# Carries and reciprocals of the late attention columns done inside the attention fix-up, two operations a pair

**Profiler page.** How to read it: one execution, slowest core, us unless ns; L and a number is a source line. 1 busy time by engine, 2 the same in 40 slices (tenths; PEclk the granted TensorE clock), 3 DMA queues, 4 the chain that set the end, 5 groups by cost and what they waited for, 6 DMA issues and landing times.

```text
span 1569.0 us, 34719 instructions
## 1 busy us (share of the span) xinstructions
PE 1200.4 (77%) x9184; PEld 1074.3 (68%) x9184; DVE 1328.5 (85%) x5156; ACT 1215.4 (77%) x4231; POOL 1036.6 (66%) x1182
## 2 busy tenths in 40 slices
PE   1998889988988885078888887778888868676760
PEld 0888888888888884067778776666666657665660
DVE  2888899999999998989999996999999978666661
ACT  0899999999999997059999998999999983222220
POOL 2666666666666661036666666888888865777776
PEclk9999999999999998589999998999999999889895
DMA  5999999999999996935555556999999953333321
GB/s 177 302 331 326 328 316 334 327 321 320 324 323 323 318 323 228 322 119 178 184 181 177 177 177 228 303 281 294 288 289 289 288 191 94 93 96 96 95 84 37
DMA packets 210148, 372.00 MB, mean 237 GB/s; under 512 B 36740, under 2 KB 67821, under 8 KB 208935
## 3 DMA queue, kind: packets, MB, share of 16 engines
q1 hardware_dynamic: 120822, 200.48, 41.0%
q10 hardware_dynamic: 57771, 108.12, 18.5%
q0 software_dynamic: 31360, 61.17, 13.1%
HBM read 231.39 MB, written 161.37 MB: 250 GB/s over the span
## 4 chain that ended last, share of the span: by engine, by line
DVE 49%; ACT 19%; issue 12%; POOL 12%; DMA 3%; PE 3%; DVEq 1%; SPq 1%; POOLq 0%; ACTq 0%
POOL out_z L514 12%; DVE stats L980 11%; DVE hpre L1086 7%; DVE hpre L1226 6%; ACT hout L724 6%; ACT scan_buf L724 6%; DVE scan_buf L1190 4%; DVE val L1032 3%; ACT big L752 2%; DVE big L1216 2%; DVE own L1173 2%; DVE val L1162 1%; DMA out_z<-hout 1%; DVE hout L990 1%; DVE nb L985 1%
## 5 line engine op out<-in xcount | busy, mean ns | idle before, releaser
L980 DVE BATCH_NORM_STATS2 stats<-hpre 128x6 f32<-128x256 f32 x882 | 334.1, 419 | 1.8
L724 ACT ACTIVATE hout<-hpre,nb,rs 128x128 f32<-128x128 f32 x686 | 292.3, 480 | 3.9 <-DVE hout L990 3.2
L466 POOL DMA_INDIRECT ring_a<-in_x,gidx x196 | 184.9, 943 | 165.8 <-PE pt L556 136.5
L724 ACT ACTIVATE scan_buf<-hpre,nb,rs 128x128 f32<-128x128 f32 x686 | 292.0, 481 | 2.5 <-DVE scan_buf L990 1.8
L1086 DVE SCALAR_TENSOR_TENSOR hpre<-pd,beta,xg 128x128 f32<-128x128 f32 x784 | 221.2, 344 | 29.0 <-DVE beta L1079 1.0
L565 PE MATMUL pd<-w_sx,scan_buf 128*128 128x129 f32 x1568 | 229.2, 275 | 0.0
L469 POOL DMA_INDIRECT ring_b<-in_x,gidx x196 | 186.0, 949 | 60.6 <-issue 60.6
L499 POOL DMA_INDIRECT big<-h_tab,gidx x196 | 193.3, 986 | 36.5 <-POOL big L505 29.9
L619 PEld LDWEIGHTS pk<-w_sb,scan_buf 128*128 128x128 f32 x1568 | 208.7, 194 | 6.9
L565 PEld LDWEIGHTS pd<-w_sx,scan_buf 128*128 128x128 f32 x1568 | 206.9, 191 | 2.8
L619 PE MATMUL pk<-w_sb,scan_buf 128*128 128x128 f32 x1568 | 207.7, 276 | 0.0
(11 more groups left out here) (208 smaller groups left out, 3468.1 us busy)
## 6 DMA issues: line engine op xcount, KB each, us to landing
xg<-in_x SPq DMA_DIRECT2D x196, 256.0 KB
scan_buf<-in_xT SPq DMA_DIRECT2D x196, 256.0 KB
val<-h_tab SPq DMA_DIRECT2D x139, 256.0 KB, 4.9
h_tab<-hout ACTq DMA_DIRECT2D x98, 256.0 KB
h_tab<-scan_buf ACTq DMA_DIRECT2D x98, 256.0 KB
out_z<-hout ACTq DMA_DIRECT2D x98, 256.0 KB
out_z<-scan_buf ACTq DMA_DIRECT2D x98, 256.0 KB
h_two<-h_tab SPq DMA_DIRECT2D x57, 256.0 KB, 8.1
```

Of the source, the lines that this page charges most:

```text
L466: gp.indirect_dma_start(out=ring_a[:, u, :], out_offset=None, in_=x[:, :], in_offset=bass.IndirectOffsetOnAxis(ap=gidx[:, k, 0:1], axis=0))\
L724: ins = act.activation(hout[ju][:, i * D:(i + 1) * D], hpre[:, ju, i * D:(i + 1) * D], ACT.Identity, bias=nb_of(ju, i), scale=rs_of(ju, i))
L980: ins = dve.bn_stats(stats[:, ju, i, :, :].rearrange("p j s -> p (j s)"), two)
```

**Timings so far.**

| what | value |
|---|---|
| median of 3 runs | 1569.07 us (1565.54 to 1570.52) |
| profiled execution | 1570.6 us, span 1569.0 us |
| granted TensorE clock, mean | 0.947 |
| DVE busy over the span | 1328.5 us (85%) |
| ACT busy over the span | 1215.4 us (77%) |
| PE busy over the span | 1200.4 us (77%) |
| POOL busy over the span | 1036.6 us (66%) |

**Task.**

```python
xm = x @ W_n2m
e = edge_attr @ W_edge
q, k, v = (xm @ W_q + b_q), (xm @ W_k + b_k), (xm @ W_v + b_v)      # 4 heads of 16
ee = e @ W_e
alpha = sum(q[dst] * (k[src] + ee), -1) / sqrt(16)
alpha = segment_softmax(alpha, dst)            # exp(alpha - max) / sum over the edges of a node
out = segment_sum((v[src] + ee) * alpha, dst)
x_r = xm @ W_skip + b_skip
beta = sigmoid([out, x_r, out - x_r] @ W_beta)
x1 = layernorm(x + (beta * x_r + (1 - beta) * out) @ W_m2n)
x2 = layernorm(x1 + relu(x1 @ w1 + segment_sum((x1 @ w2)[src] * edge_weight, dst) + b))
```

**Change tried.**

`alpha` and `val` are cut at column TH = 98. Ahead of b1 the carry is added to both halves of `alpha` (8 operations of 98 columns for 4 of 196), and only the first half is inverted and gets the carries of `val`. The second half is done at the end of steps 0 to 35 of b1, in `late_piece`: two rows of `val` in each of the first 32 steps, the inversion of one head in each of the next 4. The exponentials of the second half (`late`) go to the space of `mloc_b`, because b1 writes over `cexp`. From column pair 49 on, the products wait for the last piece.

```diff
+    TH = T // 2
-        mloc = [own[:, 0:2 * (T + 1)].rearrange("p (h t) -> p h t", h=2), sb("mloc_b", [P, 2, T + 1])[:, :, :]]
+        mloc_b = sb("mloc_b", [P, 2 * (T + 1)])
+        mloc = [own[:, 0:2 * (T + 1)].rearrange("p (h t) -> p h t", h=2), mloc_b[:, :].rearrange("p (h t) -> p h t", h=2)]
+        late = mloc_b[:, 0:H * TH].rearrange("p (h t) -> p h t", h=H)
...
-            act.activation(cexp[:, :, :], cexp[:, :, :], ACT.Exp).then_inc(S["sc_act"], 1)
+            act.activation(late, cexp[:, :, TH:T], ACT.Exp)
+            act.activation(cexp[:, :, 0:TH], cexp[:, :, 0:TH], ACT.Exp).then_inc(S["sc_act"], 1)
...
-            for h in range(H):
-                ins = dve.scalar_tensor_tensor(out=alpha[:, h, :], in0=cexp[:, h, :], scalar=carn[:, DM + h:DM + h + 1],
-                                               in1=alpha[:, h, :], op0=ALU.mult, op1=ALU.add)
+            for first, factor in ((0, cexp), (TH, late)):
+                for h in range(H):
+                    some = alpha[:, h, first:first + TH]
+                    ins = dve.scalar_tensor_tensor(out=some, in0=factor[:, h, 0:TH],
+                                                   scalar=carn[:, DM + h:DM + h + 1], in1=some,
+                                                   op0=ALU.mult, op1=ALU.add)
             link(ins)
-            dve.reciprocal(alpha[:, :, :], alpha[:, :, :])
-            for h in range(H):
-                for c in range(C):
-                    ins = dve.scalar_tensor_tensor(out=val[:, h, c, :], in0=cexp[:, h, :],
-                                                   scalar=carn[:, h * C + c:h * C + c + 1], in1=val[:, h, c, :],
-                                                   op0=ALU.mult, op1=ALU.add)
+
+            def add_carry(first, factor, i):
+                some = val[:, i // C, i % C, first:first + TH]
+                return dve.scalar_tensor_tensor(out=some, in0=factor[:, i // C, 0:TH], scalar=carn[:, i:i + 1], in1=some,
+                                                op0=ALU.mult, op1=ALU.add)
+
+            def late_piece(s):
+                if s < H * C // 2:
+                    add_carry(TH, late, 2 * s)
+                    piece_done(add_carry(TH, late, 2 * s + 1))
+                elif s < H * C // 2 + H:
+                    part_d = alpha[:, s - H * C // 2, TH:T]
+                    piece_done(dve.reciprocal(part_d, part_d))
+
+            dve.reciprocal(alpha[:, :, 0:TH], alpha[:, :, 0:TH])
+            for i in range(H * C):
+                ins = add_carry(0, cexp, i)
             ins.then_inc(S["sc"], 1)
             dve.wait_ge(S["sc"], 6)
...
             def b1_gather_o(k):
                 if k > 1:
                     dve.wait_ge(S["t_b1"], k - 1)
+                if k >= TH // 2:
+                    last_piece()
...
                     if g >= 3:
                         d2_rows(g - 3)
+                late_piece(s)
```

**Outcome.** The edit cost 0.71% of the run time.

| | before | after |
|---|---|---|
| median of 12 runs each | 1569.42 us | 1581.36 us (1578.07 to 1584.19) |
| profiled execution, span | 1569.0 us | 1577.8 us |
| granted TensorE clock, mean | 0.947 | 0.946 |
| DVE busy | 1328.5 us | 1337.8 us |
| ACT busy | 1215.4 us | 1216.9 us |

The ratio is 1.0071, 95% interval [1.0053, 1.0088]: the change costs 11 us, 8 to 14.

What follows compares the result with a forecast made beforehand. The prediction took VectorE (DVE) as the limit of a step: pieces in the fix-up cost 13.8 us, the earlier start gains 4.6 us, net 9.2 us slower, so 1578.3 us, range 1570.5 to 1584 us.

Steps and rivals of the forecast that it cites:

- VectorE as the limit of a step: In the fix-up: VectorE, busy 18.46 us of 20 with short gaps, leads the chain of waits and limits a step.
- Had ScalarE set the step: In the fix-up, the other side: pieces cost 3 us in VectorE's slack, all 8.6 us arrives, 1563.5 us; chance of faster 0.08.
- What hides the pieces: In the fix-up: of 17.3 us of pieces, early waits hide some 1.5 us and small gaps perhaps 2 us, leaving 13.8.
- How much of the head start arrives: At the fix-up's start: VectorE is free 8.6 us earlier, but TensorE waits for the first h_two loads; about 4.6 us gained.
- the group could not be there before 675 us: First group loaded from h_two: loads issued at 671.89 us, some 3 us allowed for landing, so hardly there before 675 us.
- The shift is carried to the end: Behind the fix-up: the net 9.2 us stays to the end, because scatters, gathers and the rest of d2 follow it.

**Why the prediction was right.**

The kernel became 11 us slower (ratio 1.0071, interval [1.0053, 1.0088]; 1569.4 to 1581.4 us). The forecast was 1578.3 us, 9.2 us slower. Its sign, its mechanism and most of its size were right; one term of its sum was too kind by some 2 us. Times below that are counted from the first copy start at the first of the 57 copies that SyncE makes before the fix-up, because the stage before it ends at a different time in each execution.

**The main cause.** VectorE sets every step of the attention fix-up, and the change puts into 36 of its steps work that costs nearly its full length there, while only half of the head start won for it arrives. With the work on the second half of the columns left out altogether, the fix-up took 262.0 us from its sixth to its last product; with it, 278.0 us; in the kernel before, 262.4 us. So the late pieces cost 15.6 to 16.0 us. Against that stand 4.2 us that the earlier start was worth at the sixth product. The net at the last product, by the traces of the two kernels, is 15.6 - 4.2 = 11.4 us. With both halves done ahead of the fix-up and nothing moved, the last product came 8.1 us late: most of the loss is the cutting, and the move adds 3.3 us.

**The moved work had become larger.** The forecast put a carry over 98 columns at 0.23 us where one over 196 takes 0.332 us. The trace of the changed kernel has 14.79 us for 64, 0.231 each. So a carry cut in two takes 0.13 us longer in all. The kernel with both halves ahead of the fix-up took 1.0054 of the time before [1.0019, 1.0088], its first product 8.8 us late. The slope between the two sizes is (332 - 231) / 98 = 1.03 ns a column, and what is left at 98 columns, by a straight line through these two sizes, is some 0.13 us, more than half of the operation. The Trainium skill (VectorE: DVE Perf Modes, section "The TRN2 errata — SBUF-src ops pay a fixed extra latency per instruction") says that the latency of SBUF, where these tiles lie, shows between instructions, so that one large tile pays it once and many small tiles pay it each. The trace agrees in kind, with the 0.13 us a cut. From the Trainium skill's row for VectorE on that page, 58 cycles plus one a column at 0.96 GHz, comes an estimate of 0.163 us at 98 columns. The plain subtractions of that size follow each other after 0.17 us, but these carries after 0.231 us, and the measurement decides.

**VectorE as the limit of a step: held.** By busy time ScalarE looked the fuller engine, 19.09 us of 20 against 18.46. With the pieces it fell to 16.68 us and VectorE rose to 18.73; the mean step, by the starts of the products, grew from 2.85 us ((945.4 - 683.0) / 92) to 3.35 us ((783.9 - 700.2) / 25). ScalarE's busy time a step hardly changed, 2.72 us before (19.09 / 20 of 2.85) and 2.79 us with the pieces: its share fell because the step had become longer. Had ScalarE set the step, the pieces would have cost nearly nothing; leaving them out gave 16.0 us back.

**What hides the pieces: the step that was mis-sized.** The forecast let the waits at the start hide 1.5 us and the small gaps of VectorE 2 us more, so that 17.3 us of pieces would cost 13.8. The first two pairs of late carries, 0.9 us, did run in early waits of VectorE. Behind the sixth product, 30 pairs of carries at 0.46 us and four inversions at 0.67 us make 16.5 us and cost 15.6 to 16.0. The gaps hid nearly nothing: they were 1.54 us in 20 before and 1.27 us in 20 after, which for steps of 2.85 and 3.35 us is 0.22 and 0.21 us a step. They lie between an operation and the next one that reads its result, and a piece at the end of the step doesn't fill them. So 17.4 us of pieces cost 15.6 to 16.0 us; 1.4 to 1.8 us were hidden where the forecast had 3.5. This is most of the 2.2 us between the 9.2 us forecast and the 11.4 us seen at the last product; the other 0.4 us is the start, worth 4.2 us for the 4.6 forecast.

**How much of the head start arrives: held.** VectorE was free 8.5 us earlier, forecast 8.6. The forecast cut this to 4.6 us, because TensorE works in order and its first group of the second layer is loaded only when 57 copies are through. It was so: VectorE had formed the fourth product at 667.64 us, and TensorE transposed it at 677.88 us, behind the group that it turned at 673.96 us. TensorE did wait 3.14 us for that load; counted from the first copy it turned the group 5.1 us earlier than before, and VectorE's sixth product, the first that waits behind that turn, was 4.2 us earlier. With the first four loads issued early, the changed kernel lost that wait, its sixth product came 5.0 us sooner still, and it took 1.0031 of the time before [1.0002, 1.0061]. The kernel before with the same early loads stayed at 0.9997 [0.9967, 1.0027], so the loads bind only once VectorE is early. That the group could not be there before 675 us was half a microsecond too late: that is 52.3 us after the first copy of the kernel before, and the changed kernel began on it 51.8 us after its own.

**The shift is carried to the end: held.** 11.4 us at the last product were still 10.9 us at the first scatter of the last stage, and 9.3 us at the end of the two traces. From the first to the last of these scatters it took 255 to 257 us in the traces of both kernels and of the four variants, with no relation to what they changed, which blurs the end by about 2 us.

**What to carry to other kernels.**

Before work is moved under a loop, find which engine sets the loop by asking what its gaps are: here an engine at 92% whose gaps lay between dependent operations had no room, even beside one at 95%. Price the cut pieces, not half of the whole: with 0.13 us of 0.23 us fixed, cutting 68 operations in two added 9 us of work before anything was moved. And when a stage is made to begin earlier, look up the other things it begins with; here a load behind 57 copies held back half of 8.5 us.

**What the runs showed of the hardware.**

The operations on VectorE here that read a per-partition scalar from memory take longer from start to start than those that don't, beyond their columns. Carries of 98 columns start 0.231 us apart, plain subtractions of 98 columns 0.17 us apart. In the fix-up of the changed kernel two operations of the carries' kind (L1210, 128 columns, such a scalar) last 0.61 us together at 0.35 us each, so 0.26 us apart; one of the same kind with 512 columns and a constant in its place (L1246) is followed after 0.60 us (683.00 to 683.60 us in the timeline of DVE). Less the 1.03 ns a column worked out above for the carries, that leaves 0.13 us for the first and 0.07 us for the second. No run here separates the scalar from the other differences between these operations.

TensorE came back to its full level at different times after its pause. Its granted clock was 0.50, the lower of its two levels (1.2 GHz), while it stood idle during the carries. Its transposes of 128 columns took about 0.42 us there and 0.27 us at the upper level (2.4 GHz). In the changed kernel, where it began at 666.19 us and then waited 3.14 us for the load, they were still 0.42 us long at 677.88 us; the granted clock was 0.52 from 678 to 679 us and 1.00 behind that. With the early loads it worked from 667.83 us on without that wait; its granted clock was 0.86 from 673 to 674 us and 1.00 behind that. The wait for the load so cost more than its own 3.14 us: the sixth product moved by 5.0 us when it was gone.
